# Two graph layers on one core: how rows 2 to 14 of layer 0 are turned from features to nodes

### Which function is being tuned?

```python
def layer0(x, adj, neigh_W, lin_W):
    h = x @ neigh_W.T
    deg = adj.sum(axis=1, keepdims=True) + 1.0
    h = adj @ h / deg
    return concatenate([x, h], axis=-1) @ lin_W.T

def layer1(X, A_hat, w, W_agg):
    agg = relu((A_hat @ X) @ W_agg)
    s = sigmoid(w)[:, None]
    return s * agg + (1.0 - s) * X

x = layernorm(x + layer0(x, adj, neigh_W, lin_W))
x = layernorm(x + layer1(x, adj, w, W_agg))
```

### What does the change do?

Rows 2 to 14 of layer 0 are moved rows now, not only 10 to 14. In such a row, features 64 to 127 go through squares in `sumT` and eight GpSimd copies; features 0 to 63 are turned by eight VectorE transposes of 32 partitions by 128 elements each, straight from the PSUM bank to their place in `partial_in`. The steps of a moved row lie earlier and end at tile 15 instead of 17. GpSimd's copies stand ahead of the store of the partial sums, and its loads in layer 1 wait for the last `part` of layer 0.

```diff
-MOVED_ROWS = range(10, BLOCKS - 1)
+MOVED_ROWS = range(2, BLOCKS - 1)
 SQUARE = 32
 SQUARES = P // SQUARE
-ACT_STEPS["moved"] = {3: "partial", 10: "scale", 14: "std", 17: "x1 hi"}
-DVE_STEPS["moved"] = {5: "squares", 9: "inverse", 11: "y", 12: "stats a", 13: "stats b", 14: "rstd", 15: "norm a",
-                      16: "norm b", 17: "x1 lo"}
+DIRECT = SQUARES // 2
+ACT_STEPS["moved"] = {3: "partial", 7: "scale", 12: "std", 15: "x1 hi"}
+DVE_STEPS["moved"] = {2: "squares", 3: "feats 0", 4: "feats 1", 6: "inverse", 8: "y", 9: "stats a", 10: "stats b",
+                      12: "rstd", 13: "norm a", 14: "norm b", 15: "x1 lo"}
...
-            for n in range(BLOCKS - FIRST_SHARING):
-                pool.wait_ge(partial_copied, n + 1)
-                pool.dma_start(partials[n, :, :], stage_flat).then_inc(partial_stored, 16)
-                r = n + FIRST_SHARING
+            for r in range(BLOCKS):
                 if r in MOVED_ROWS:
                     pool.wait_ge(squares_made, moved_before(r + 1))
-                    pool.wait_ge(part_made, r)
+                    if r:
+                        pool.wait_ge(part_made, r)
                     squares = sumT[:, :].rearrange("p (s n) -> p s n", s=SUBS)
-                    for feats in range(SQUARES):
+                    for feats in range(DIRECT, SQUARES):
                         fr = slice(feats * SQUARE, (feats + 1) * SQUARE)
                         for some in range(SQUARES):
                             nr = slice(some * SQUARE, (some + 1) * SQUARE)
                             done = nc.gpsimd.tensor_copy(moved_v[nr, :, fr], squares[fr, :, nr])
                     done.then_inc(squares_moved, 1)
+                if r >= FIRST_SHARING:
+                    n = r - FIRST_SHARING
+                    pool.wait_ge(partial_copied, n + 1)
+                    pool.dma_start(partials[n, :, :], stage_flat).then_inc(partial_stored, 16)
...
-                    if i == 1:
-                        pool.wait_ge(part_made, BLOCKS - 1)
+                    pool.wait_ge(part_made, BLOCKS)
...
                 elif step == "scale":
                     act.wait_ge(inv_made, b + 1)
+                    if r in MOVED_ROWS:
+                        act.wait_ge(feats_moved, moved_before(r + 1))
...
-                    nc.vector.transpose(sumT[:, :], acc[r % 2][:, :]).then_inc(squares_made, 1)
+                    nc.vector.transpose(sumT[DIRECT * SQUARE:, :], acc[r % 2][DIRECT * SQUARE:, :]).then_inc(squares_made, 1)
+                elif step in ("feats 0", "feats 1"):
+                    if r:
+                        dve.wait_ge(part_made, r)
+                    fr = slice(0, SQUARE) if step == "feats 0" else slice(SQUARE, 2 * SQUARE)
+                    sums = acc[r % 2][fr, :].rearrange("f (s n) -> f s n", s=SUBS)
+                    for some in range(SQUARES):
+                        nr = slice(some * SQUARE, (some + 1) * SQUARE)
+                        done = nc.vector.transpose(moved_v[nr, :, fr], sums[:, :, nr])
+                    if step == "feats 1":
+                        done.then_inc(feats_moved, 1)
...
-                            pe.wait_ge(squares_made, moved_before(r - 1))
+                            pe.wait_ge(feats_moved, moved_before(r - 1))
```

More of the change, by code:

```diff
@@ L264, in graph_two_layers @@
         squares_moved = sem("squares_moved")
+        feats_moved = sem("feats_moved")
         part_made = sem("part_made")
@@ L389, in finish @@
                     act.wait_ge(tile_used, ROW_END[r])
-                    if r:
+                    if turned_before(r):
                         act.wait_ge(turned_made, turned_before(r))
@@ L529, in finish @@
                     dve.wait_ge(tile_used, ROW_END[r])
-                    dve.wait_ge(turned_made, turned_before(r))
-                    dve.wait_ge(squares_moved, moved_before(r))
-                    nc.vector.transpose(sumT[:, :], acc[r % 2][:, :]).then_inc(squares_made, 1)
+                    if turned_before(r):
+                        dve.wait_ge(turned_made, turned_before(r))
+                    if moved_before(r):
+                        dve.wait_ge(squares_moved, moved_before(r))
+                    nc.vector.transpose(sumT[DIRECT * SQUARE:, :], acc[r % 2][DIRECT * SQUARE:, :]).then_inc(squares_made, 1)
[9 more added lines that the diff above has]
+                        done.then_inc(feats_moved, 1)
                 elif step == "inverse":
```

### What does the profiler show before the change?

How to read it: one execution, slowest core, us unless ns; L and a number is a source line. 1 busy time by engine, 2 the same in 40 slices (tenths; PEclk the granted TensorE clock), 3 DMA queues, 4 the chain that set the end, 5 groups by cost and what they waited for, 6 DMA issues and landing times.

```text
span 1454.3 us, 16488 instructions
## 1 busy us (share of the span) xinstructions
PE 1444.4 (99%) x6530; PEld 1200.0 (83%) x6530; DVE 1047.8 (72%) x761; ACT 889.6 (61%) x725; POOL 83.2 (6%) x135
## 2 busy tenths in 40 slices
PE   9999999999999999999999999999999999999998
PEld 8878888888888888888888888888888888888886
DVE  6898787676574755646464656445988989998998
ACT  7777666556464454535354535335778778777876
POOL 0000000000000000002030303010000000000000
PEclk9999999999999999999999999999999999999999
DMA  9899997787685766757575757567999999999990
GB/s 355 291 354 357 340 376 298 276 341 292 251 331 206 296 241 258 263 207 273 204 285 207 276 195 295 188 255 302 422 420 407 390 395 388 393 403 392 386 379 34
DMA packets 65596, 444.40 MB, mean 306 GB/s; under 512 B 7728, under 2 KB 8368, under 8 KB 13552
## 3 DMA queue, kind: packets, MB, share of 16 engines
q1 hardware_dynamic: 61488, 431.32, 77.6%
q0 software_dynamic: 3600, 11.80, 2.2%
q10 hardware_dynamic: 432, 0.23, 0.1%
HBM read 435.19 MB, written 8.13 MB: 305 GB/s over the span
## 4 chain that ended last, share of the span: by engine, by line
PE 98%; DVE 1%; ACT 1%; DMA 0%; issue 0%; ACTq 0%; DVEq 0%
PE acc L788 25%; PE acc L769 25%; PE acc L770 25%; PE h_ps L788 7%; PE h_ps L769 7%; PE h_ps L770 7%; PE h_ps L693 2%; PE turned L710 1%; DVE adj_lo L621 0%; PE turned L705 0%; DMA w_sb<-w_nodes 0%; ACT adj_hi L463 0%; PE acc L728 0%; ACT L457 0%; PE acc L736 0%
## 5 line engine op out<-in xcount | busy, mean ns | idle before, releaser
L621 DVE TENSOR_TENSOR adj_lo<-ring,adj_hi 128x2048 fp32r<-128x2048 f32 x303 | 693.9, 2291 | 354.7 <-ACT adj_hi L463 353.7
L463 ACT CAST adj_hi<-ring 128x2048 fp32r<-128x2048 f32 x303 | 580.3, 1915 | 472.8 <-PE h_ps L770 274.0
L769 PE MATMUL acc<-adj_hi,h 128*128 128x512 f32 x1020 | 398.2, 390 | 0.2 <-ACT adj_hi L463 0.2
L770 PE MATMUL acc<-adj_hi,h 128*128 128x512 f32 x1020 | 397.2, 389 | 0.0
L788 PE MATMUL acc<-adj_lo,h 128*128 128x512 f32 x1020 | 273.3, 390 | 0.4 <-DVE adj_lo L621 0.4
L621 DVE TENSOR_TENSOR adj_lo<-late_ring,adj_hi 128x2048 fp32r<-128x2048 f32 x103 | 235.8, 2289 | 32.3 <-ACT adj_hi L463 31.5
L769 PE MATMUL acc<-adj_hi,x_hi 128*128 128x512 f32 x604 | 236.5, 392 | 0.0
L463 ACT CAST adj_hi<-late_ring 128x2048 fp32r<-128x2048 f32 x103 | 197.3, 1916 | 63.5 <-PE acc L770 50.3
L770 PE MATMUL acc<-adj_hi,x_lo 128*128 128x512 f32 x604 | 235.1, 389 | 0.0
L788 PEld LDWEIGHTS acc<-adj_lo,h 128*128 128x128 f32 x1020 | 191.0, 188 | 41.8 <-DVE adj_lo L621 2.2
L769 PEld LDWEIGHTS acc<-adj_hi,h 128*128 128x128 f32 x1020 | 191.5, 188 | 39.8 <-ACT adj_hi L463 0.6
(11 more groups left out here) (92 smaller groups left out, 506.7 us busy)
## 6 DMA issues: line engine op xcount, KB each, us to landing
ring<-adj_tiles SPq DMA_DIRECT2D x303, 1024.0 KB, 6.0
late_ring<-adj_tiles SPq DMA_DIRECT2D x103, 1024.0 KB, 7.8
x_cols<-xT SPq DMA_DIRECT2D x16, 256.0 KB, 7.5
partials<-stage POOLq DMA_DIRECT2D x15, 256.0 KB, 3.9
partial_in<-partials POOLq DMA_DIRECT2D x15, 256.0 KB, 7.0
out<-stage POOLq DMA_DIRECT2D x15, 256.0 KB, 6.5
ring<-adj_tiles SPq DMA_DIRECT2D x2, 512.0 KB, 7.3
setup<-lin_WT SPq DMA_DIRECT2D x1, 128.0 KB, 2.3
```

Source lines behind the costliest of these rows:

```text
L463: nc.scalar.copy(adj_hi[:, p % HI_BUFS, :], raw(slot)).then_inc(hi_made, 1)
L621: nc.vector.tensor_tensor(adj_lo[:, p % LO_BUFS, :], raw(PLACES[p][0]), adj_hi[:, p % HI_BUFS, :].bitcast(F32), ALU.subtract).then_inc(lo_ ...
L769: nc.tensor.matmul(bank_[:, :], feat_hi[:, chunk + k, :], hi, start=(first and k == 0), stop=False)
L770: done = nc.tensor.matmul(bank_[:, :], feat_lo[:, chunk + k, :], hi, start=False, stop=(p == LAST_JOB and k == TILE_CHUNKS - 1))
```

### What were the times without the change?

| what | value |
|---|---|
| time, median of 3 runs | 1458.81 us (1455.27 to 1459.56) |
| profiled execution: its time, its span | 1456.1 us, 1454.3 us |
| PE busy | 1444.4 us, 99% of the span, granted clock 0.999 |
| DVE busy | 1047.8 us, 72% |
| ACT busy | 889.6 us, 61% |
| POOL busy | 83.2 us, 6% |
| chain that ended last | PE 98%, DVE 1%, ACT 1% |
| HBM traffic over the span | 305 GB/s |

### What happened to the run time?

The kernel now needs 0.51% more time.

The changed kernel takes 1464.59 us (median of 6 runs, 1463.70 to 1465.31) against 1456.74 us before, measured beside it (6 runs). The ratio is 1.0051, with a 95% interval of 1.0042 to 1.0061: the change costs 7.85 us. The profiled execution's span is 1461.9 us, against 1454.3 before.

The account below looks back on a forecast made before the run. The prediction took TensorE to bound the kernel. From 1458.8 us it took 3.5 us for removed turns and added 3.3 us of new stalls, giving about 1459 us, with 1454 to 1467 us in 8 of 10 cases.

Parts of the forecast that it names:

- eight turns: Rows 2 to 9 no longer turn on TensorE; each turn holds the chain 0.44 us, so 3.5 us saved.
- What bounds the kernel: TensorE, 98% of the chain of waits; the change pays only for TensorE time removed, costs only where late VectorE holds TensorE.
- The stall counted on: Behind a row's two transpose steps, TensorE was to stall 0 to 0.25 us per row, 3.3 us over thirteen rows.
- The step that failed: After the next row's third and fourth tile, four VectorE transposes each: about 1.0 us, subtraction 0.57 then 1.15 us late.
- the norm's two operations: Two VectorE operations of 128 elements that delay the next subtraction by 0.51 us; the basis for pricing four transposes.
- The squares cost nothing: VectorE's squares, 0.71 us, were to fall into a longer idle time right after a row's end and cost nothing.
- 6.6 us was forecast: Eight GpSimd copies among subtractions: about 6.6 us, after sixteen took 13.2 us; done before the inverse, 10.9 us after the squares.
- The forecast's strongest way to slower: Late GpSimd copies delay the inverse, and what follows holds TensorE 1 us in each of thirteen rows, giving 1468 us.
- The number of rows: Thirteen rows get the new VectorE transposes, and each was counted with 0.25 us of stall.

### Why the prediction missed the direction, though its range held the time

The forecast was 1459 us, no change, in a range of 1454 to 1467 us; measured is 1464.59 us, slower by 0.51%, an outcome that had been given a chance of 0.28. The forecast's terms add up to -0.2 us and the change cost 7.85 us; the time is only 5.6 us off because the kernel before was put at 1458.81 us and measured 1456.74 us beside the change. So the range held the time by its width, and not by its mechanism. The main cause: behind each of twelve rows VectorE's new transposes make its subtraction 1.84 us late, more than TensorE can wait out, and together with the smaller stall of the tile before TensorE loses 1.04 us. That is 12.5 us, against 3.8 us saved by eight turns. With the same transposes spread over four tiles instead of two, the stall fell to about 0.2 us behind seven rows, and the kernel took 1455.40 us, the same as before the change (1455.66 us).

The points one by one:

- **What bounds the kernel.** TensorE: right. For the subtraction, about 1.1 us of lateness was to be free, or about 0.9 us if the weight load waits, too: the 0.9 held. The 1.1 us came from the chain of waits, which puts the low-part matmuls of a tile at 302.98 us; TensorE's timeline starts them at 302.82 us, 0.96 us behind the end of the subtraction (301.86 us). In the changed kernel they start at 294.88 us against 293.98 us on the undisturbed beat (291.26 + 2.72), so of the 1.84 us of lateness 0.94 us was free. A lateness of 0.86 us (the transposes' output in one group of partitions) cost nothing, 0.91 us cost 0.12 us, and 1.04 us (the transposes spread over four tiles) cost 0.20 to 0.23 us. The stall counted on, 0.25 us, already went by the smaller margin, so this is not what failed.
- **What the turns give back.** 8 x 0.44 = 3.5 us was forecast; by the starts of the tiles it is 8 x 0.48 = 3.8 us. With each step of four transposes made one large transpose, so that no stall was left behind them, the kernel was 2.9 us faster than before (interval 1.8 to 4.5 us).
- **The step that failed: four transposes were to cost VectorE about 1.0 us.** They cost 1.31 us. The forecast's size came from the norm's two operations, which delay the next subtraction by 0.51 us. But each of these begins 0.08 us before the one in front ends, and the new transposes don't: they stand 0.32 us apart at 0.31 us each, the first waits for the end of the subtraction and the subtraction for the end of the last. From the end of one subtraction to the start of the next a step takes 1.31 us (287.58 to 288.89 us), against idle time of about 0.4 us. Lateness was to be 0.57 and 1.15 us; it was 0.91 and 1.84 us. The stall per row was to be 0 to 0.25 us and was 1.04 us: the 0.3 us that each step took more, 0.69 us of lateness after two of them, fell whole on TensorE, as the margin was used up.
- **Why they don't overlap.** Each of the four writes to another group of 32 partitions. With all eight writing to partitions 0 to 31 of a free buffer, in the same two steps, four took 0.90 us in place of 1.27, and the stall behind them was gone. The Trainium skill, "VectorE: DVE Perf Modes", section "Two Vector instructions with no wait between them", has a model for this: an operation starts only after all earlier ones have finished if its output begins in another quadrant of 32 partitions than the last output into that memory did, or an input in another quadrant than the last input from that memory. The traces agree: with one large transpose a step, the first step's output began at partition 0 and the subtraction behind it started 0.06 us ahead of its end (287.81 against 287.87 us), while the second step's began at partition 32 and the subtraction started 0.03 us after its end (290.81 against 290.78 us). The part on inputs fits one more reading, which no run tested by itself: with all outputs in one group, the first transpose of each step still began 0.03 to 0.04 us behind the subtraction's end (287.69 against 287.65 us, 290.79 against 290.76 us), and its input from PSUM began at another group than the transpose before it (64, then 0, then 32).
- **The squares cost nothing.** Right: 0.72 us of squares left 0.58 us idle before the next subtraction.
- **GpSimd's copies.** 6.6 us was forecast and 6.58 measured, 5.6 us before the inverse. The forecast's strongest way to slower, the inverse held by late copies, counted 13 us of stalls where 12.5 us came, but by the wrong way: with one copy in place of eight the stalls stayed behind the same twelve rows, and one execution took 1466.82 us. That wait did appear elsewhere: where the transposes wrote to one group of partitions, the copies took 11.73 us, and the inverse waited 0.54 us.
- **The number of rows.** Thirteen were counted, twelve stall; row 14 is followed by shared tiles, which take TensorE 5.44 us each and leave VectorE time enough.

The account, 12.48 - 3.84 = +8.6 us, is 0.8 us above the measured 7.85 us. With the transposes spread, the account gives -2.4 us and the runs gave -0.3 us (interval -2.2 to +0.6). Waits for tiles from HBM behind row 1, 1.2 us in the profiled execution of that kernel, are part of it; the rest stays open.

### What carries over to other kernels?

Work put into the gaps of an engine that feeds the bottleneck is free only up to a lateness that can be read from the trace: gap per tile, and margin between the feed's end and its use. Here the margin was about 0.9 us and the gap about 0.4 us a tile. Add up what neighbouring steps pile up before the gaps can take it back; the same work over twice the tiles left 1.5 us of stalls here, in place of 12.5 us. Price a small VectorE operation by operations that write to the same partitions as their neighbours do, and add about 0.1 us for each change of the group of 32 partitions (0.32 against 0.21 us a transpose here).

### What did the runs show of the hardware that was not expected?

- A VectorE transpose of 32 x 128 elements from PSUM to SBUF costs 0.32 us start to start when each writes to another group of 32 partitions, and about 0.21 us when all write to the same group (0.90 us for four, the last one 0.27 us long). One of 32 x 512 elements took 0.71 us.
- The closer VectorE's operations stood, the longer GpSimd's copies took: eight took 6.58 us beside transposes that waited for each other, 8.94 us beside one large transpose a step, and 11.73 us beside overlapping small ones. In the last case a copy that met a subtraction took 2.31 us or more in place of 0.29 us. The Trainium skill, "SBUF — State Buffer", section "SBUF: two separate sides", says that VectorE with two SBUF inputs and a GpSimd operation that reads SBUF exclude each other for a whole instruction; the long copies here, which end just behind the subtractions' ends, agree.
- A late operand cost TensorE more than its lateness: the four low-part matmuls behind the wait took 1.05 us in place of 0.91 us.
